# Gated attention block on one core: a hand-ordered end, dummy matmuls in two early steps, and the second norm's inverse variances on Pool

**Profiler page.** The page is one execution under the profiler, slowest core; times in us unless marked ns, Lnnn a source line. Parts: engine busy times, 40 slices in busy tenths (PEclk is TensorE's granted clock), DMA queues, the critical chain, the costliest instruction groups (busy, mean ns, idle before and its releaser), DMA issues. The chain is left out here.

```text
span 235.3 us, 8388 instructions
## 1 busy us (share of the span) xinstructions
PE 213.0 (91%) x2996; PEld 148.0 (63%) x2996; DVE 192.7 (82%) x568; ACT 188.2 (80%) x1064; POOL 111.1 (47%) x230
## 2 busy tenths in 40 slices
PE   7999779899999999999999999999999988888680
PEld 3455446467666776667666766677666856567570
DVE  4697976766799998999899988999797877676865
ACT  3198999899898989898998989898989999894120
POOL 4583453375444743275445844374334444443330
PEclk9999999999999999999999999999999999999887
DMA  5992100010001000110001000100001000000001
GB/s 153 318 351 76 47 4 0 4 47 0 3 12 61 3 26 0 35 39 22 6 25 45 21 9 0 59 15 25 0 25 46 26 3 24 3 5 21 24 22 45
DMA packets 8649, 9.71 MB, mean 41 GB/s; under 512 B 928, under 2 KB 6432, under 8 KB 8480
## 3 DMA queue, kind: packets, MB, share of 16 engines
q1 hardware_dynamic: 8464, 8.98, 11.9%
q10 hardware_dynamic: 144, 0.20, 0.2%
HBM read 5.11 MB, written 2.10 MB: 31 GB/s over the span
## 5 line engine op out<-in xcount | busy, mean ns | idle before, releaser
L325 ACT ACTIVATE probs<-s_ps,neg_max 128x128 f32<-128x128 f32 (+1 forms) x512 | 165.6, 384 | 1.3 <-DVE neg_max L704 1.0
L325 ACT ACTIVATION_READ_ACCUMULATOR probs<-s_ps,neg_max 128x1 f32 x512 | 128.1, 251 | 0.0
L702 DVE TENSOR_REDUCE neg_max<-s_ps 128x4 f32<-128x512 f32 x64 | 44.2, 690 | 22.2 <-PE s_ps L524 21.1
L524 PE MATMUL s_ps<-q_apart,k_all 32*64 32x256 f32 (+1 forms) x1024 | 56.3, 334 | 0.0
L417 POOL TENSOR_TENSOR inv_sum<-inv_row,head_here 128x32 f32<-128x32 f32 x32 | 7.7, 241 | 92.3 <-DVE inv_row L711 92.3
L524 PEld LDWEIGHTS s_ps<-q_apart,k_all 32*64 32x64 f32 x1024 | 32.6, 131 | 21.7 <-issue 13.5
L333 ACT ACTIVATE relu<-f_ps 128x512 f32<-128x512 f32 x32 | 19.1, 598 | 29.1 <-PE f_ps L569 29.1
L582 PE MATMUL n_ps<-late_sb,hidden 128*128 128x128 f32 x256 | 37.5, 291 | 0.8 <-POOL hidden L434 0.7
L434 POOL TENSOR_TENSOR hidden<-relu 128x512 f32<-128x512 f32 x32 | 33.7, 1052 | 8.2 <-ACT relu L333 8.2
L582 PEld LDWEIGHTS n_ps<-late_sb,hidden 128*128 128x128 f32 x256 | 32.2, 195 | 6.2 <-issue 4.5
L569 PE MATMUL f_ps<-x_t,wfc_c 128*128 128x256 f32 x128 | 35.3, 400 | 0.0
(11 more groups left out here) (97 smaller groups left out, 220.7 us busy)
## 6 DMA issues: line engine op xcount, KB each, us to landing
out<-x_all SPq DMA_DIRECT2D x16, 128.0 KB, 1.8
q_apart<-q_full SPq DMA_DIRECT2D x28, 64.0 KB, 1.9
ctx_all<-in_ctxT SPq DMA_DIRECT2D x1, 1536.0 KB, 15.4
late_sb<-in_w_late SPq DMA_DIRECT2D x1, 576.0 KB, 7.8
ctx_all<-in_ctxT SPq DMA_DIRECT2D x2, 256.0 KB, 5.0
x_all<-in_x SPq DMA_DIRECT2D x1, 256.0 KB, 6.7
qkv_sb<-in_w_qkv ACTq DMA_DIRECT2D x1, 193.0 KB, 2.9
x_all<-in_x SPq DMA_DIRECT2D x1, 192.0 KB, 4.3
```

The lines of the kernel that those rows point to most:

```text
L325: e = act.activation(probs[s % 2][:, start:start + w], src, ACT.Exp, bias=neg_max[:, s % 2, c:c + 1], accum_out=row_sum[:, s % 2, c:c + 1])
L524: m = pe.matmul(dst[:, 2:4, 0:HALF] if high else dst[:, 0:2, :], keys, q_apart[rows, g % QRING, j:SHARE:2, at + high * HALF:at + T], start ...
L702: dve.tensor_reduce(neg_max[:, s % 2, p * 4:p * 4 + 4].rearrange("p (b j) -> p b j", b=UNIT), blocks[:, :, 0:2, :], AX_X, ALU.max, negate= ...
```

**Timings so far.**

| what | value |
|---|---|
| median, lowest, highest of 3 runs | 241.53, 237.82, 244.3 us |
| profiled execution: own time, span | 237.82, 235.3 us |
| busy in the span: PE, DVE, ACT, Pool | 213.0, 192.7, 188.2, 111.1 us |
| steady stretch 105 to 165 us: PE, DVE, ACT, Pool busy | 58.73, 54.74, 53.76, 31.84 us of 60 |
| stretch 220 to 235 us: PE, DVE, ACT, Pool busy | 8.73, 10.42, 1.79, 3.25 us of 15 |
| granted TensorE clock, 14 to 205 us and 220 to 235 us | 1.00 and 0.78 of full |

**Reference program.**

```python
x = x + tanh(g_xattn) * attention(layernorm(x), ctx)   # 32 sequences, 128 x 128, 16 heads of 8
# attention: softmax over the query axis of the masked scores, then @ v, @ Wc.T + bc
x = x + tanh(g_ffn) * ffn(layernorm(x))

def ffn(x):
    h = square(relu(x @ W_fc.T))          # 128 -> 512
    y = h @ W_proj.T                      # 512 -> 128
    # 5 steps of a leaky membrane: mem = 0.9 mem + y - (mem > 1); output = spikes / 5
```

**Modification.** The step loop stops after step 30. What is left of the last three pairs is written out in a fixed order: ACT squares some of the halves in place of Pool; the last pair is taken apart into its two sequences, each with its own transpose, expansion (512 columns into one free score bank), contraction and store; of the last two pairs and the two single sequences, DVE writes five bf16 comparisons each and PE adds them in PSUM by five matmuls with an identity, in place of DVE's compare-and-add. In steps 2 and 3, PE runs three 512-column bf16 matmuls on zeros ahead of each of the two score units. In all steps but the end, the add of epsilon and the inverse of the second norm's variance move from DVE (add, reciprocal) to Pool (add, power of -1), at odd steps ahead of the weighing of v.

```diff
-LAST = B + 5
+MAIN = B - 1
+P13, P14 = NG - 3, NG - 2
+S30, S31 = B - 2, B - 1
...
+            for f in range(P13 - 1, P14 + 1):
+                store(f)
+            for i, s in enumerate((S30, S31)):
+                sp.wait_ge(result_ready, P14 + 2 + i)
+                sp.dma_start(out_tok[:, s, :], seq(s)).then_inc(stored, 16)
+            sp.wait_ge(stored, 16 * (NG + 1))
...
+            exps(2 * S31)
+            exps(2 * S31 + 1)
+            rectify(P13, 1)
+            act.wait_ge(relu_ready, 2 * P13 + 2)
+            act.wait_ge(proj_done, 2 * P13)
+            act.activation(hidden[:, 1, :], relu[:, 1, :], ACT.Square).then_inc(hidden_by_act, 1)
+            act.wait_ge(fc_done, 2 * P14 + 1)
+            act.wait_ge(hidden_ready, 2 * P13 + 1)
+            act.activation(relu[:, 0, :], m_ps[:], ACT.Relu).then_inc(relu_ready, 1)
+            act.wait_ge(fc_done, 2 * P14 + 2)
+            act.wait_ge(hidden_by_act, 1)
+            act.activation(relu[:, 1, :], f_ps[:], ACT.Relu).then_inc(relu_ready, 1)
+            for i in range(G):
+                act.wait_ge(last_fc_done, i + 1)
+                act.activation(last_relu[:, i, :], s_ps[:, 2 * i + 1, :], ACT.Relu).then_inc(last_relu_ready, 1)
+                act.wait_ge(last_relu_ready, i + 1)
+                c = slice(0, FF // 2 if i else FF)
+                act.activation(last_hidden[:, i, c], last_relu[:, i, c], ACT.Square).then_inc(hidden_by_act, 1)
+            for i in range(G):
+                act.wait_ge(last_proj_done, i + 1)
+                act.wait_ge(last_inv_ready, i + 1)
+                act.activation(last_current[:, 2 + i, 0, :], s_ps[:, 2 * i, T:T + D], ACT.Copy,
+                               scale=inv_var2[:, 3, i:i + 1]).then_inc(last_current_ready, 1)
...
+            def inv_var2_of(f):
+                pool.wait_ge(moments2_ready, G * f + G)
+                if f >= 1:
+                    pool.wait_ge(inv_var2_ready, f)
+                pool.tensor_tensor(var_eps2[:], moments2[:, f % 4, :, 1], eps[:, 0:G], ALU.add).then_inc(var_eps2_ready, 1)
+                pool.wait_ge(var_eps2_ready, f + 1)
+                pool.tensor_tensor(inv_var2[:, f % 4, :], var_eps2[:], minus_one[:], ALU.pow).then_inc(inv_var2_ready, 1)
...
+                if s >= 3 and s % 2 == 1:
+                    inv_var2_of((s - 3) // 2)
...
+            add_bias(S31)
+            inv_var2_of(P14)
+            weigh_v(S31)
...
+            pool.wait_ge(last_relu_ready, 2)
+            c = slice(FF // 2, FF)
+            pool.tensor_tensor(last_hidden[:, 1, c], last_relu[:, 1, c], last_relu[:, 1, c], ALU.mult)\
+                .then_inc(hidden_ready, 1)
...
+            def fill(s):
+                if 2 <= s < 4:
+                    pe.wait_ge(wfc_ready, 1)
+                    idle(f_ps[:], 3)
...
+            for s in range(MAIN):
+                fill(s)
+                scores(2 * s + 2)
...
+                fill(s)
+                scores(2 * s + 3)
...
+            def turn_last(i):
+                pe.wait_ge(x2_ready, S30 + i + 1)
+                pe.wait_ge(exp_done, 2 * S31 + 1 + i)
+                pe.transpose(s_ps[:, 2 * i, 0:T], seq(S30 + i), ident[:]).then_inc(last_turned, 1)
+            def expand_last(i):
+                pe.wait_ge(last_t_ready, i + 1)
+                for c in range(4):
+                    m = pe.matmul(s_ps[:, 2 * i + 1, c * T:(c + 1) * T], wfc_c[:, c * 128:(c + 1) * 128], last_t[:, i, :],
+                                  start=True, stop=True)
+                m.then_inc(last_fc_done, 1)
+            def contract_last(i):
+                for c in range(4):
+                    if c == 0:
+                        pe.wait_ge(hidden_by_act, 2 + i)
+                    if c == 2 and i == 1:
+                        pe.wait_ge(hidden_ready, 2 * P14 + 2)
+                    m = pe.matmul(s_ps[:, 2 * i, T:T + D], last_hidden[:, i, c * T:(c + 1) * T], wproj[:, c, :],
+                                  start=(c == 0), stop=(c == 3))
+                m.then_inc(last_proj_done, 1)
+            def count_spikes(ps, i, n):
+                pe.wait_ge(spikes_ready, i + 1)
+                for j in range(STEPS):
+                    m = pe.matmul(ps, ident_bf[:], spikes[:, i, j, 0:n, :], start=(j == 0), stop=(j == STEPS - 1))
+                m.then_inc(spikes_counted, 1)
+            attend(S30)
+            pe.wait_ge(x2_ready, 2 * P14 + 2)
+            pe.wait_ge(v_ready, NPG)
+            for i in range(G):
+                m = pe.transpose(m_ps[:, i * T:(i + 1) * T], seq(2 * P14 + i), ident[:])
+            m.then_inc(x2_turned, 1)
+            expand(P13, 1)
+            mix_heads(S30)
+            pe.wait_ge(x2_t_ready, P14 + 1)
+            expand_into(m_ps, P14, 0)
+            pe.wait_ge(current_ready, P13)
+            pe.wait_ge(hidden_ready, 2 * P13 + 1)
+            contract_half(P13, 0)
+            turn_last(0)
+            pe.wait_ge(relu_ready, 2 * P13 + 2)
+            expand_into(f_ps, P14, 1)
+            pe.wait_ge(hidden_by_act, 1)
+            contract_half(P13, 1)
+            expand_last(0)
+            attend(S31)
+            mix_heads(S31)
+            turn_last(1)
+            pe.wait_ge(current_ready, P13 + 1)
+            pe.wait_ge(hidden_ready, 2 * P14)
+            contract_half(P14, 0)
+            expand_last(1)
+            pe.wait_ge(hidden_ready, 2 * P14 + 1)
+            contract_half(P14, 1)
+            contract_last(0)
+            pe.wait_ge(relu_ready, 2 * P14 + 1)
+            count_spikes(m_ps[:, 0:G * D], 0, G)
+            contract_last(1)
+            pe.wait_ge(relu_ready, 2 * P14 + 2)
+            count_spikes(f_ps[:, 0:G * D], 1, G)
+            count_spikes(s_ps[:, 1, 0:D], 2, 1)
+            count_spikes(s_ps[:, 3, 0:D], 3, 1)
...
-            def var_eps2_of(f):
-                dve.wait_ge(moments2_ready, G * f + G)
-                dve.tensor_scalar(var_eps2[:], moments2[:, f % 4, :, 1], EPS, None, ALU.add).then_inc(var_eps2_ready, 1)
-
-            def inv_var2_of(f):
-                dve.wait_ge(var_eps2_ready, f + 1)
-                dve.reciprocal(inv_var2[:, f % 4, :], var_eps2[:]).then_inc(inv_var2_ready, 1)
...
+            def last_t_of(i):
+                dve.wait_ge(last_turned, i + 1)
+                dve.tensor_copy(last_t[:, i, :], s_ps[:, 2 * i, 0:T]).then_inc(last_t_ready, 1)
+            def inv_var2_last(i):
+                dve.wait_ge(moments2_ready, S30 + i + 1)
+                dve.tensor_scalar(last_var_eps[:, i:i + 1], moments2[:, 3, i, 1:2], EPS, None, ALU.add)\
+                    .then_inc(last_var_ready, 1)
+                dve.wait_ge(last_var_ready, i + 1)
+                dve.reciprocal(inv_var2[:, 3, i:i + 1], last_var_eps[:, i:i + 1]).then_inc(last_inv_ready, 1)
+            def current_pair(f):
+                dve.wait_ge(proj_done, 2 * f + 2)
+                dve.wait_ge(inv_var2_ready, f + 1)
+                dve.tensor_tensor(last_current[:, f - P13, :, :], spike_ps.rearrange("p (b d) -> p b d", b=G),
+                                  inv_var2[:, f % 4, :].unsqueeze(2).to_broadcast([T, G, D]), ALU.mult)\
+                    .then_inc(current_ready, 1)
+            def spikes_pair(f):
+                dve.wait_ge(current_ready, f + 1)
+                for j in range(STEPS):
+                    m = dve.tensor_scalar(spikes[:, f - P13, j, :, :], last_current[:, f - P13, :, :], LEVELS[j], None,
+                                          ALU.is_gt)
+                m.then_inc(spikes_ready, 1)
+            def result_pair(f, ps):
+                dve.wait_ge(spikes_counted, f - P13 + 1)
+                xs = x_all[:, f * G:(f + 1) * G, :]
+                dve.scalar_tensor_tensor(out=xs, in0=ps.rearrange("p (b d) -> p b d", b=G), scalar=spike_gain[:], in1=xs,
+                                         op0=ALU.mult, op1=ALU.add).then_inc(result_ready, 1)
+            def spikes_last(i):
+                dve.wait_ge(last_current_ready, i + 1)
+                for j in range(STEPS):
+                    m = dve.tensor_scalar(spikes[:, 2 + i, j, 0, :], last_current[:, 2 + i, 0, :], LEVELS[j], None,
+                                          ALU.is_gt)
+                m.then_inc(spikes_ready, 1)
+            def result_last(i):
+                dve.wait_ge(spikes_counted, 3 + i)
+                xs = seq(S30 + i)
+                dve.scalar_tensor_tensor(out=xs, in0=s_ps[:, 2 * i + 1, 0:D], scalar=spike_gain[:], in1=xs,
+                                         op0=ALU.mult, op1=ALU.add).then_inc(result_ready, 1)
+            attn_t_of(S30)
+            dve.wait_ge(x2_turned, P14 + 1)
+            dve.wait_ge(fc_done, 2 * P14 - 2)
+            dve.tensor_copy(x2_t[:, P14 % 2, :], m_ps[:, 0:G * T]).then_inc(x2_t_ready, 1)
+            count_of(P13 - 1, 0)
+            x2_of(S30)
+            count_of(P13 - 1, 1)
+            invert(S31)
+            stats2_of(S30)
+            last_t_of(0)
+            moments2_of(S30)
```

(128 more changed lines are left out.)

**Forecast.** DVE's queue was to bound the end, PE and ACT the steady steps. The end saves 6 us, zero matmuls lose 0 to 0.5: about 231 from the profile, 235 from the median, so 232.0 us, range 227.5 to 237.5.

**After the run.** Faster: a run takes 2.0% less time than it did.

The changed kernel takes 234.8 us (median of 12 runs, 231.22 to 238.37) against 242.62 us before (median of 12, 236.35 to 244.66). The ratio is 0.9798, 95% interval 0.9707 to 0.9889; it compares only the executions near each kernel's fastest, while many others of both kernels are slower at a lower mean granted clock, and that counts in the medians. So the change gains 2.0% among the former, clear of the noise, and 7.8 us between the medians; whether it is faster by more than 2% the interval leaves open.

A forecast was written before the change was run, and what follows sets the result against it.

The forecast's parts named there:

- The end: After the last exponential: overlapped chains, PE adding spikes, 12 us of work plus 1 to 2 us waits, 6 us earlier.
- DVE's own queue: After DVE's last row inversion at 213.5 us: 6.3 us of compares and adds plus 5.7 us of other passes.
- three counting passes: In DVE's queue at the end: three compare-and-add passes at 525 ns each, 1.6 us.
- The steady steps: Steady steps: little change; DVE loses 0.4 us a pair, PE and ACT set the step, Pool's added work fits its idle time.
- The feared 15 us: Odd steps: Pool's power delays the weighing of v by 1 us each, ending at about 250 us; chance of slower 0.03.
- The starting level: Whole kernel: profiled 237.8 us gives about 231, median 241.53 us some 235; 232 taken between them.
- The zero matmuls: Steps 2 and 3, where PE waits for exponentials anyway and the clock was 1.00: 0 to 0.5 us lost.
- a remark on other executions: Steps 2 and 3: the loss holds unless the zero matmuls guard a clock that falls in other executions; no size given.

**Why the prediction came out wrong in size.**

The direction was right, the size was not. Forecast were 232.0 us, 9.5 us or 4% below the known median of 241.53; measured are 234.8 us, 7.8 us less than the 242.62 of the kernel before in the same series, and 2.0% less among the executions near each kernel's fastest. The main cause of the gain is the new end: from the last exponential to the last result it takes 13.76 us where the old one took 19.56. In the profiled execution 3.02 us are lost again to an early fall of PE's clock, for which the forecast had no term. What moved the median further are the zero matmuls of steps 2 and 3: where they are left out, the clock falls a second time.

- **The end: right in its length, not in its path.** The forecast had DVE's own queue set it, with 12 us of work and 1 to 2 us of waits, 6 us less than before. Measured are 13.76 us, 5.8 less, and 13.75 or 13.76 in every profile with the new end. But DVE was busy for 11.23 us of it and waited for 2.5, and from 222.8 to 228.2 us the chain that ended last ran on PE, which was busy for 11.85 us. So the length is right partly by luck: less work and longer waits make up for each other, and within the work three counting passes, taken at 525 ns each or 1.6 us, took 2.89 us, two of them beside Pool's squares. And of the 5.8 us only some 4 are the order of the work: where its clock stayed near 1.00, the old end took 18.13 us with the inverse on DVE and 17.79 with it on Pool. The other 1.4 to 1.8 go with the low clock of the profile before (0.72 from 220 to 226 us); the new end kept 1.00 throughout.
- **The steady steps: right.** That the move of the inverse from DVE to Pool changes little was forecast, and with an undisturbed clock they last the same: 191.92 us before, with the inverse on DVE, and 191.77 with the power on Pool. Pool's 13.5 us of added work went into time in which it waited for DVE. The feared 15 us did not come.
- **The starting level and the early fall: the step that failed, and the one that made the time longer than forecast.** From the profiled 237.8 us the sum gave 231, from the median 235, and 232 was put between them. Measured from the median that is 9.5 us less, and the terms of the sum, 6 us from the end and 0 to 0.5 us lost to the zeros, account for 6 at most. The profile before was an execution in which the early clock never fell, and a fall was put at nothing. The change does nothing for the first fall, which comes at PE's wait in step 1 for the first spread of q (the transfers that lay q out for the scores), ahead of the zeros. The changed kernel's profile has that fall, and it costs 3.02 us (194.94 us of steps in place of 191.92), half of what the end wins; eight of its twelve executions have that profile's mean clock of 0.985 or a lower one. With zeros in that wait too, the mean clock was 0.997 to 1.00 and all six executions came within 232.35 to 233.29 us. Reckoned from the best executions on both sides, 236.35 less the 5.5 us won behind the exponentials is 230.9 us, and 231.22 was the best measured; the median of 234.8 lies 3.6 us above that, about the price of the first fall.
- **The zero matmuls: a second step that failed, to the other side.** They were put at nothing to half a microsecond lost, since the clock of the one profile was 1.00 there, with a remark on other executions that did not enter the sum. Most executions of the kernel before run at a lower mean clock than that profile's 0.985: in one series nine of eleven had 0.929 to 0.969, and took 240.69 to 246.23 us. Put alone into the kernel before, the zeros brought the median from 245.6 to 236.92 us, and 1.4% among the executions near the fastest; taken alone out of the changed kernel, its median of 234.8 became 237.31 us in another series. Of 36 executions with these zeros none had a mean clock below 0.971; of 13 with the new end and without them, eight had 0.969 or less. In the two profiles without them in which the clock had fallen once, it fell again at about 33 and 35 us, and the steps took 198.2 and 199.8 us in place of 194.8 to 196.2. That the slower executions of the kernel before also have two falls is likely by their mean clocks, but none of them was profiled.

The Trainium skill, "TensorE: Matmul & The Clock Gate", section "HAM oscillation — how this bites in real kernels", tells of a kernel that drops to the low clock behind waits for DMA; the trace agrees, with a wait of 1.93 us for the spread of q and a clock of 0.50 behind it.

Left open: what sets how often the first fall comes. With the inverse back on DVE and no zeros in step 1, one of six executions had a mean clock of 0.985 or less, and the median was 231.68 us, below the 232.56 of the kernel with zeros in step 1. And whether a zero matmul less, or one placed later, would serve step 1 without the 1 us by which the best times rose there: it was not tried.

**What to carry to other kernels.**

Read the granted clock of several executions before taking one profile's time as the level to subtract from: a profile with the clock at 1.00 says little of the executions that make the median. A part that looks idle in one profile, like zero matmuls ahead of a wait, can be worth more in the median than the reordering of an end: in one series, each added alone to the kernel before, the zeros gave 8.7 us and the end 6.4, while among the executions near the fastest the zeros gave 1.4% and the end 3.2%. And when PE comes sooner to a transfer that ends at its own time, the wait grows (here from 0.40 to 1.93 us, with the transfer at 21.58 us in both), and the wait can cost its clock as well (3.02 us).

**What was not expected of the hardware.**

- When the zero matmuls were taken out, the clock fell behind a wait of 1.50 us and close to a second one of 1.04 us, 2.7 us later, and stayed at the lower level for some 13 us (to about 47 us), with PE busy all the time from 36 us on: the same score matmuls took 1.56 us in place of 0.88. In the profile before, waits of 0.82 and 1.05 us in the same place were followed by a clock of 1.00.
- DVE's compare-and-add passes with two operands in SBUF took 809 ns each in the new end against 525 over the kernel before. One at 216.24 us, with Pool idle, took 0.41 us; three, 2.89 us together, ran while Pool squared two halves (1.19 and 1.04 us):

```profile
216.24 0.41 DVE L915 SCALAR_TENSOR_TENSOR count<-current,count 128x256 f32<-128x256 f32 x1
...
218.14 2.89 DVE L915 SCALAR_TENSOR_TENSOR count<-current,count 128x256 f32<-128x256 f32 x3
218.24 1.19 POOL L514 TENSOR_TENSOR hidden<-relu 128x512 f32<-128x512 f32 x1 [0.25 <-ACT relu L376]
...
219.71 1.04 POOL L517 TENSOR_TENSOR hidden<-relu 128x512 f32<-128x512 f32 x1 [0.28 <-PE n_ps L739]
```

In the chain of work that ended last the second and the third of them stand singly, with 1.16 us from 218.56 us on and 1.29 from 219.74 on.

The Trainium skill, "SBUF — State Buffer", section "Terms", states that DVE and GpSimd take turns at a shared port pair, held for a whole instruction; the longer passes agree with that, each ending some 0.3 us behind the end of its square, but the port itself no trace shows.

- Pool's power on 128x2 took 704 ns, against 1,020 ns on 128x4.
